# TensorE's order inside an attention step: the units of the row-maximum pass between the two score pairs

**Profile.** One profiled execution on the slowest core, in us unless ns is written; L12 is line 12 of the kernel. 1 busy time (PEld: TensorE's weight loads), 2 busy tenths in 40 slices (PEclk: granted clock), 3 DMA queues, 4 the chain that ended last, 5 costly groups with the idle time before them and its releaser, 6 DMA issues.

```text
span 751.8 us, 10935 instructions
## 1 busy us (share of the span) xinstructions
PE 670.3 (89%) x3189; PEld 316.6 (42%) x3189; DVE 504.7 (67%) x1000; ACT 357.9 (48%) x456; POOL 182.6 (24%) x245
## 2 busy tenths in 40 slices
PE   3898888999999999999998798995899999999991
PEld 2443443333333333333333232232564467667540
DVE  6664896899999999999997694069342235455253
ACT  2652115767677776776765567703510023333220
POOL 1024444122222420413213011045207100000073
PEclk9999896999999999999999899997779999999996
DMA  8655125317132261323229100151204325555273
GB/s 324 282 149 142 45 71 202 109 27 222 45 72 79 53 210 35 65 78 72 74 74 297 43 23 18 43 237 57 112 1 177 103 81 160 166 168 151 88 220 114
DMA packets 44589, 88.10 MB, mean 117 GB/s; under 512 B 16848, under 2 KB 17488, under 8 KB 42896
## 3 DMA queue, kind: packets, MB, share of 16 engines
q1 hardware_dynamic: 21872, 42.84, 17.7%
q0 software_dynamic: 18224, 36.74, 16.7%
q10 hardware_dynamic: 4464, 8.13, 3.1%
HBM read 55.28 MB, written 32.11 MB: 116 GB/s over the span
## 4 chain that ended last, share of the span: by engine, by line
PE 62%; DVE 18%; DMA 7%; issue 6%; POOL 3%; ACT 2%; SPq 1%; DVEq 0%; POOLq 0%; ACTq 0%
PE ps L1117 24%; PE ps L1273 15%; PE ps L1239 14%; DVE mxh L870 13%; PE ps L1434 4%; DMA rt<-o_d 3%; DMA sgu_sb<-in_wqkv 2%; POOL wgu_sb L547 2%; PE ps L1408 2%; DMA o_d<-r 1%; PE ps L1428 1%; PE ps L1259 1%; DVE tmp L961 1%; DMA wgu_sb<-moe_d,pos 1%; DMA r<-inv_d 0%
## 5 line engine op out<-in xcount | busy, mean ns | idle before, releaser
L870 DVE TENSOR_REDUCE mxh<-ps 128x1 f32<-128x512 f32 x512 | 319.4, 681 | 44.4 <-PE ps L1239 40.0
L640 ACT ACTIVATE rx<-ps 128x1024 f32<-128x1024 f32 x256 | 247.8, 1021 | 115.1 <-PE ps L1259 114.5
L1239 PE MATMUL ps<-k_ring,q_ring 48*128 48x512 f32 x512 | 184.8, 485 | 20.2 <-DVE mxh L870 11.1
L1239 PEld LDWEIGHTS ps<-k_ring,q_ring 48*128 48x128 f32 x512 | 74.7, 188 | 189.5 <-DVE mxh L870 181.5
L1273 PE MATMUL ps<-rx,r 128*32 128x512 f32 x1024 | 142.2, 617 | 0.8 <-ACT rx L640 0.7
L1117 PE MATMUL ps<-r,sgu_sb 128*128 128x512 f32 x208 | 96.9, 626 | 2.0 <-ACT r L667 2.0
L1259 PE MATMUL ps<-q_ring,k_ring 50*128 50x512 f32 x512 | 93.4, 416 | 3.0 <-issue 1.6
L400 POOL DMA_DIRECT2D q_ring<-rt x32 | 18.6, 586 | 197.3 <-DVE rt L902 197.3
L1117 PEld LDWEIGHTS ps<-r,sgu_sb 128*128 128x128 f32 x208 | 41.3, 202 | 52.9 <-issue 50.5
L1117 PE MATMUL ps<-wgu_sb,r 128*128 x248 | 59.0, 381 | 1.4 <-issue 1.4
L1060 DVE TENSOR_SCALAR r<-ps,mcol 128x128 f32<-128x128 f32 x124 | 42.3, 403 | 26.6 <-PE ps L1408 26.6
(11 more groups left out here) (179 smaller groups left out, 538.6 us busy)
## 6 DMA issues: line engine op xcount, KB each, us to landing
r<-rows_d SPq DMA_DIRECT2D x31, 256.0 KB, 3.2
moe_d<-r ACTq DMA_DIRECT2D x31, 256.0 KB, 3.1
rows_d<-c_bc POOLq DMA_DIRECT2D x3, 2560.0 KB, 12.0
wgu_sb<-in_wmod SPq DMA_DIRECT2D x1, 4096.0 KB, 25.0
q_parts_d<-wgu_sb SPq DMA_DIRECT2D x16, 256.0 KB, 3.2
q_ring<-q_parts_d POOLq DMA_DIRECT2D x32, 128.0 KB, 3.2
o_d<-r SPq DMA_DIRECT2D x16, 256.0 KB, 2.0
r<-in_wd SPq DMA_DIRECT2D x1, 4096.0 KB, 12.8
```

The costliest lines, as they stand in the source:

```text
L640: nc.scalar.activation(probs[:, (2 * s + i) % 4, :], ps[:, 2 * i:2 * i + 2, :].rearrange("p b n -> p (b n)"), ACT.Exp, scale=DH ** -0.5).t ...
L870: V.reduce_max(mxh[:, half, slot:slot + 1], bank, AX).then_inc(max_read, 1)
L1239: T.matmul(bank, q_ring[r, par, half, h, t * P:(t + 1) * P], k_ring[r, par, kh * HALF:(kh + 1) * HALF], start=True, stop=True).then_inc(ma ...
```

**Old kernel.**

| what | value |
|---|---|
| time, median of 3 runs | 749.74 us (749.02 to 751.73) |
| the profiled execution: its time, its span | 753.56 us, 751.8 us |
| PE (TensorE) busy | 670.3 us, 89% of the span |
| DVE (VectorE) busy | 504.7 us, 67% |
| ACT (ScalarE) busy | 357.9 us, 48% |
| DVE reductions of the units (L870), 512 | 319.4 us, mean 681 ns |
| ACT exponentials (L640), 256 | 247.8 us, mean 1021 ns |
| shares of the chain that ended last | PE 62%, DVE 18% |
| PE L1239 (units), L1273 (pv), L1259 (scores) in that chain | 14%, 15%, 1% |
| granted TensorE clock, mean | 0.951 |

**Task.**

```python
k = jnp.repeat(k, N_REP, axis=1)          # 8 key heads, each used by 4 query heads
v = jnp.repeat(v, N_REP, axis=1)
scores = jnp.einsum('bhqd,bhkd->bhqk', q, k) / np.sqrt(HEAD_DIM)
attn = jax.nn.softmax(scores, axis=-1)    # needs the maximum of each row of scores
out = jnp.einsum('bhqk,bhkd->bhqd', attn, v)
```

**Patch.** Within a step the second score pair moves behind the first two units, and the other two units move ahead of pv. The numbers of matmuls, their shapes, the order of the units among themselves, and the three banks stay.

```diff
                 for s in range(16):
                     score(g, par, s, 0, first)
+                    slots(2)
                     score(g, par, s, 1, first)
                     slots(2)
                     if s > 0:
                         pv(g, par, s - 1, first)
                     elif not first:
                         pv(g - 1, 1 - par, 15)
-                    slots(2)
                     if s % 8 == 3:
                         slots(1)
                 slots(len(PERIOD) - done)
```

**Effect.** Change in run time: +3.3%.

| | before | changed |
|---|---|---|
| time, median | 750.74 us (749.02 to 755.2, 4 runs) | 777.03 us (774.69 to 779.27, 4 runs) |
| ratio, 95% interval | | 1.0334 (1.0292 to 1.0377) |
| profiled execution: time, span | 753.56 us, 751.8 us | 779.27 us, 777.5 us |
| granted TensorE clock, mean | 0.951 | 0.939 |

The kernel became slower by 26 us, the way that was forecast, and the time lies in the range, near its upper end.

The account below looks back on a forecast made before the run. A loop through VectorE and TensorE was taken to bound mid-attention: reduction, fourth unit, pv, score pair, unit. Eight steps become 8 x 2.935 + 0.62 = 24.1 us, 1.27 us more; over 117 steps 18.6 us, giving 768 us, range 757 to 778.

Parts of the forecast that it names:

- the loop, not an engine, sets the step: Mid-attention: a loop through VectorE and TensorE sets the 2.70 us step; VectorE works 2.48 us, idles 0.22 us.
- 0.235 us for a pair: Mid-attention loop: the next step's first score pair, now between pv and the next unit, adds 0.235 us.
- 2.935 us for a step: Regular attention step after the change, with one score pair in the loop; VectorE idles some 0.45 us in it.
- The way to the other side: Attention: two units queued ahead of pv keep VectorE fed, step 2.48 us, 26 us saved, 724 us; chance of faster 0.07.
- The pauses: Fifth unit and maximum's transpose: 1.23 us per eight steps, about half covered by VectorE's longer idle time, leaving 0.62 us.
- 18.6 us: Whole attention: 1.27 us more per eight steps, over about 117 steps holding units, adds 18.6 us.

Follow-up runs that it names:

- the first three experiments: Changed kernel with first score pair behind two units: 753.33 us; changed kernel with both score pairs first: 802.22 us; kernel before with only second score pair moved: 779.92 us.

**Why the prediction was right in its mechanism, and short in its size.**

**The main cause.** The changed order puts a score pair between pv and the next unit. That pair stands in the loop that sets the length of an attention step: VectorE's reduction (0.69 us), the unit that waits for the freed bank (0.49 us), pv (0.99 us), and now pair and unit (0.71 us, where the units alone took 0.48 us). A regular step went from 2.70 to 2.93 us, and the kernel from 750.74 to 777.03 us. With that one pair moved out of the loop again, behind the first two units, and all else of the change kept, the kernel took 753.33 us against 753.28 us of the kernel before, and the step was 2.71 us. With both pairs in the loop the step was 3.17 us and the kernel took 802.22 us in its one execution, a part of which was at a lower clock.

**The forecast that the loop, not an engine, sets the step: right.** VectorE's four reductions stayed at 2.48 us in every order, and only its idle time moved: 0.22 us before, 0.45 us with one pair in the loop, 0.69 us with two. The written order is what matters here: the Trainium skill's "TensorE: Matmul & The Clock Gate", section "Step-by-step: what each phase is for", says that TensorE may load weights ahead but keeps its matmuls in program order. This trace agrees: in the changed kernel the score pair runs only behind pv (315.62 us, after pv's 0.99 us from 314.62 us), although ScalarE's last read of the banks that the pair writes had ended at about 314.3 us.

**The forecast of 0.235 us for a pair, and 2.935 us for a step: right.** The pair was sized by the weight loads of two pairs before; measured were 0.23 us and 2.93 us. It costs that on either side of pv: with only the second pair moved, between the waiting unit and pv, the step was 2.93 us too.

**The way to the other side, that two more units queued ahead of pv keep VectorE fed: it did not come.** The third unit was indeed done early, but the fourth waited for the first one's reduction (0.75 us without a weight load for it), and pv stood behind that. Three banks do not hold four units.

**The pauses, a little mis-sized.** The fifth unit and the maximum's transpose cost 1.23 us in the eight steps that the forecast read, and were forecast to cost 0.62 us after the change. In the eight steps shown of the changed kernel they cost 24.35 - 8 x 2.935 = 0.87 us. Over 80 like steps in mid-attention, from one five-unit step to another, the changed kernel took 241.5 us against 227.5 us. For eight steps that is 24.15 against 22.75 us, with pauses of 0.67 against 1.15 us: on average about half of them was covered, as forecast, but one stretch of eight stood for all. The 80 steps give 0.176 us a step and, over the 117 steps with units, 20.6 us, where the forecast had 18.6 us.

**What the sum left out: the clock.** After a wait for softmax sums TensorE's granted clock fell to its lower level in both kernels, in the profiled execution of the changed one for some 37 us, of the one before for some 7 us. Eight steps at that clock took 36.7 us, about 12.7 us more than at full clock; the kernel before lost 0.7 us there. The wait itself was shorter in the changed kernel (4.8 us against 7.7 us), and what lies outside the attention's steps took some 3 us less in that trace, so not all of the 12 us shows in the end. By subtraction some 6 us of the 26 us are left for the clock and the wait (26.3 - 20.6); by the interval of the ratio, 1 to 8 us. The mean granted clocks point the same way: 0.943 over the four executions of the changed kernel and 0.952 over the thirteen of the kernel before that ran beside the first three experiments. With two levels, 1.0 and 0.5, that is some 17 us more at the lower one. Among those thirteen, each us at the lower level went with about a third of a us of time (747.97 us at 0.959, 757.66 us at 0.942), so some 5 to 6 us, an estimate. The forecast had no term for this; that its range still held the time, by 1 us, is in part luck. With the 2 MB load of x issued one group of the attention later in both kernels, the low clock after the wait lasted 14 to 17 us in either, and the changed order cost 21.1 us. That agrees with about 20 us for the loop; it does not show why the clock stayed low longer, which remains open. That this load makes the wait was tried with it and did not hold.

**What to carry to other kernels.**

The runs here had three banks and four units in a cycle. With n buffers and more than n items, look for the item that waits for a buffer freed in the same cycle, and add up what the issuing engine does between that item and the next one: that sum plus one read is the cycle, whatever the engines' busy shares are. Keep the work without such a wait out of that interval, and put it where the reader of the buffers is still busy with what is queued. A repeated idle gap on the engine that should be full is the sign to look for; here the same three banks gave gaps of 0.22, 0.45 and 0.69 us by the order alone.

**What was not expected of the hardware.**

At the low clock the chain of the changed kernel holds no reduction of VectorE, as if TensorE alone set the step there.

```profile
431.54 1.86 PE ps L1273 x8
...
434.98 1.15 PE ps L1239 x2
436.13 1.86 PE ps L1273 x8
```

A step took 436.13 - 431.54 = 4.59 us. But the timeline shows the wait inside the 1.15 us of the two units.

```profile
434.59 2.48 DVE L870 TENSOR_REDUCE mxh<-ps 128x1 f32<-128x512 f32 x4 [2.11 <-PE ps L1239]
434.78 1.35 PE L1239 MATMUL ps<-k_ring,q_ring 48*128 48x512 f32 x2
...
435.33 0.28 PEld L1239 LDWEIGHTS ps<-k_ring,q_ring 48*128 48x128 f32 x1 [0.65 <-DVE mxh L870]
...
436.06 1.93 PE L1273 MATMUL ps<-rx,r 128*32 128x512 f32 x8
```

The first reduction ends at 434.59 + 0.69 = 435.28 us, the weights of the fourth unit are loaded at 435.33, and pv follows at 436.06: the same loop, with longer terms on TensorE. The orders show it too. At the low clock a step took 4.16 us in the kernel before, 4.59 us in the changed one and 5.01 us with both pairs in the loop, 0.42 to 0.43 us apart, for the same matmuls.

And the engine could be busy for 30 us by the profile (10.00 of 10.00 us in three stretches running, from 435 to 465 us) while the granted clock stayed at 0.50. After the same wait it rose again within 7 to 17 us in four other profiled executions, and after 34 us in the one with only the second score pair moved. Early in the attention, from about 115 us, it stayed low for 65 us in that same execution and for 58 us with both pairs first. So the long stretch is not the changed order's alone.
